# Expert slots: x and the activations turned by VectorE block transposes and SBUF-to-SBUF moves, down projection two slots behind

## Chip, cores and metric

The kernel runs on one core of a Trainium2 chip. The metric is the device time of one execution in microseconds; lower is better. The core has five engines that run their own instruction streams and meet at semaphores: TensorE (PE, with its weight loads shown as PEld), VectorE (DVE), ScalarE (ACT), GpSimd (POOL) and SyncE (SP). SP, ACT and POOL can also issue DMAs; the profile shows their sequencers as SPq, ACTq and POOLq. All DMAs of the core share 16 DMA engines.

## What is computed

One block of a transformer on x of shape (8, 256, 512): cross attention with a residual, then a mixture-of-experts feed-forward layer with a residual. The change touches only the second. Cut to what matters:

```python
x = x + attention(layernorm(x), ctx, ctx, Wq, Wk, Wv, Wfc, bfc)
h = layernorm(x)                       # 2048 tokens x 512
logits = h @ gate_w.T                  # 32 experts, top 4 of each token
w, sel = weights of the top 4, normed  # routing
large = sum_e cw[t, e] * (silu(h @ Wg[e]) * (h @ Wu[e])) @ Wd[e]        # 192 wide
small = the same with 16 shared experts (e // 2), 128 wide
x = x + large + 0.05 * small
```

## The kernel before, in words

`attention` (about the first 400 us) and `route` (to about 457 us) come first. `route` leaves tables in SBUF: every expert gets as many slots of 128 tokens as it needs, `tok` says which token a slot's row reads, `dst` where its result is added, `slot_e` which expert it is, and `slot_buf` in which of 4 weight buffers (`W`) it lies. This run has 78 slots. Both halves of an expert, the large and the small one, lie side by side: `IW` = 192 + 128 = 320 columns for gate and for up, and 384 rows for down.

`experts` then runs slot after slot. The buffers are doubled, by parity p of the slot. For slot s:

- POOL `gather` (L1429) fetches 128 rows of 544 floats from the DRAM tensor `xd` into `xg[p]`: 512 of the normed token, 32 routing weights. `add` (L1440) adds the slot's 128x512 result into `out` by an indirect accumulating DMA; each of these waits for the one before it.
- PE `transpose_x` (L1537): four 128x128 transposes of `xg` into PSUM, copied to `xT` by ACT `x_evac` (L1470). `gate_up` (L1543) has four float32 matmuls of 320 columns for gate and four for up (the profile counts each as two), with blocks of `xT` as the stationary side. ACT `silu` (L1474), DVE `gated` (L1515: two multiplications into `a`), PE `transpose_a` (L1553: three transposes), DVE `at_evac` (L1503), PE `down` (L1559: three matmuls of 512 columns), ACT `y_evac` (L1478: copies `y_ps` to `yb`, scaled by the token's routing weight `wt`).
- PE's order in a slot (`slot`, L1569): transposes of a of slot s-1, gate and up of s, transposes of x of s+1, down of s-1. ACT's order (L1485): silu of s, copy of x of s+1, copy of y of s-1. DVE's order (L1528 to L1532): `at_evac` of s-1, then `weights_of` and `gated` of s. `weights_of` (L1507) reads the expert's number from `slot_e` with a `value_load`, then copies one column of `xg` to `wt`.
- SP (L1406 to L1420) loads an expert's weights, 2 MB, into the buffer that its last slot has freed.

The first two slots and the end are written out; the rest is a loop of two slots per turn. Each engine's list is in program order, so an instruction that waits holds back all behind it on that engine.

Of the kernel before, what the change touches and what calls it, by code (L numbers as in the profile page):

```python
# [5 lines left out]
ALU = mybir.AluOpType  # L6
# [959 lines left out]
SMALL = 0.05  # L966
NW = 4
# [14 lines left out]
def route(nc, gw, gw_loaded, xs, ident, new, xd, out, tabs, wts, W, w_loaded, kept, xd_stored):  # L982
# [5 lines left out]
    with ExitStack() as ctx:  # L988
# [263 lines left out]
        def _(dve):  # L1252
# [53 lines left out]
            dve.memset(tok[:, NS:NS + 2], 0)  # L1306
            dve.memset(slot_e[:, NS:NS + 2], 0)
            dve.memset(slot_buf[:, NS:NS + 2], 0)
# [61 lines left out]
def experts(nc, ident, xd, out, tabs, wts, W, w_loaded):  # L1370
# [4 lines left out]
    with ExitStack() as ctx:  # L1375
# [5 lines left out]
        yidx = [sb(f"yidx{i}", [P, 1], U32) for i in range(2)]  # L1381
        xg = [sb(f"xg{i}", [P, XW], F32) for i in range(2)]
        wt = [sb(f"wt{i}", [P, 1], F32) for i in range(2)]
        xT = [sb(f"xT{i}", [P, C, P], F32) for i in range(2)]
        sg = [sb(f"sg{i}", [P, IW], F32) for i in range(2)]
        a = [sb(f"a{i}", [P, IP], F32) for i in range(2)]
        aT = [sb(f"aT{i}", [P, 3, P], F32) for i in range(2)]
        yb = [sb(f"yb{i}", [P, D], F32) for i in range(2)]

        xt_ps = [ps(f"xt_ps{i}", [P, 512]) for i in range(2)]  # L1390
        g_ps = [ps(f"g_ps{i}", [P, 512]) for i in range(2)]
        u_ps = [ps(f"u_ps{i}", [P, 512]) for i in range(2)]
        at_ps, y_ps = ps("at_ps", [P, 4, P]), ps("y_ps", [P, D])
# [3 lines left out]
        xt_full, xt_empty, gu_full = sem("xt_full2"), sem("xt_empty2"), sem("gu_full")  # L1397
        wt_ready = sem("wt_ready")
        sg_ready, a_ready, at_full, at_empty = sem("sg_ready"), sem("a_ready"), sem("at_full"), sem("at_empty")
# [3 lines left out]
        block = ctx.enter_context(nc.Block())  # L1403

# [22 lines left out]
        @block.gpsimd  # L1427
        def _(pool):
            def gather(s, p):  # L1429

                if not (isinstance(s, int) and s < 2):
                    pool.wait_ge(xt_full, s - 1)
                    pool.wait_ge(wt_ready, s - 1)
# [22 lines left out]
            add(0, 0)  # L1456
            n, last = count(pool)
            with pool.Fori(1, NS // 2) as i:  # L1458
                with pool.If(i < n):
                    for p in range(2):  # L1460
                        gather(i * 2 + p + 2, p)
                        add(i * 2 + p - 1, 1 - p)
            add(last + 1, 1)
            pool.wait_ge(y_added, last * DMA + 2 * DMA)
            for p in range(2):
                pool.wait_ge(x_loaded[p], n * DMA + DMA)

        @block.scalar
        def _(act):
            def x_evac(s, p):  # L1470
                act.wait_ge(xt_full, s + 1)
                act.copy(xT[p][:, :, :], xt_ps[p][:, :].rearrange("p (c t) -> p c t", c=C)).then_inc(xt_empty, 1)  # L1472
# [17 lines left out]

            x_evac(0, 0)
            slot(0, 0, first=True)
            slot(1, 1)
            n, last = count(act)
            with act.Fori(1, NS // 2) as i:
# [3 lines left out]
            y_evac(last + 1, 1)  # L1499

        @block.vector
        def _(dve):
            def at_evac(s, p):  # L1503
                dve.wait_ge(at_full, s + 1)
                dve.tensor_copy(aT[p][:, :, :], at_ps[:, 0:3, :]).then_inc(at_empty, 1)  # L1505

            def weights_of(s, p):  # L1507
# [3 lines left out]
                if not (isinstance(s, int) and s < 2):  # L1511
                    dve.wait_ge(y_empty, s - 1)
                dve.tensor_copy(wt[p][:, :], xg[p][:, bass.ds(e + D, 1)]).then_inc(wt_ready, 1)

            def gated(s, p):  # L1515
                weights_of(s, p)
                dve.wait_ge(sg_ready, s + 1)
                dve.tensor_tensor(a[p][:, 0:IL], u_ps[p][:, 0:IL], sg[p][:, 0:IL], ALU.mult)  # L1518
                dve.scalar_tensor_tensor(a[p][:, IL:IW], u_ps[p][:, IL:IW], SMALL, sg[p][:, IL:IW], ALU.mult,  # L1519
                                         ALU.mult).then_inc(a_ready, 1)  # L1520

            for p in range(2):
                dve.memset(a[p][:, IW:IP], 0.0)
            gated(0, 0)
            at_evac(0, 0)
            gated(1, 1)
            n, last = count(dve)
            with dve.Fori(1, NS // 2) as i:  # L1528
# [4 lines left out]
            at_evac(last + 1, 1)  # L1533

        @block.tensor
        def _(pe):
            def transpose_x(s, p):  # L1537
                pe.wait_ge(x_loaded[p], (s - p) * (DMA // 2) + DMA)
                for c in range(C):
                    m = pe.transpose(xt_ps[p][:, c * P:(c + 1) * P], xg[p][:, c * P:(c + 1) * P], ident[:, :])  # L1540
                m.then_inc(xt_full, 1)

            def gate_up(s, p, buf):  # L1543
                pe.wait_ge(xt_empty, s + 1)
                for ps_, g in ((g_ps, 0), (u_ps, 1)):
                    for c in range(C):
                        m = pe.matmul(ps_[p][:, 0:IW], xT[p][:, c, :],  # L1547
# [5 lines left out]
            def transpose_a(s, p):  # L1553
                pe.wait_ge(a_ready, s + 1)
                for c in range(3):
                    m = pe.transpose(at_ps[:, c, :], a[p][:, c * P:(c + 1) * P], ident[:, :])  # L1556
                m.then_inc(at_full, 1)

            def down(s, p, buf):  # L1559
                pe.wait_ge(at_empty, s + 1)  # L1560
                if not (isinstance(s, int) and s == 0):
                    pe.wait_ge(y_empty, s)
                for c in range(3):
                    m = pe.matmul(y_ps[:, :], aT[p][:, c, :],  # L1564
# [4 lines left out]
            def slot(s, p, first=False):  # L1569
                e = pe.value_load(slot_e[0:1, bass.ds(s, 1)], min_val=0, max_val=E_ - 1)  # L1570
                buf = pe.value_load(slot_buf[0:1, bass.ds(s, 1)], min_val=0, max_val=NW - 1)
                if not first:
                    transpose_a(s - 1, 1 - p)
# [6 lines left out]
            transpose_x(0, 0)  # L1580
            slot(0, 0, first=True)
            slot(1, 1)
            n, last = count(pe)
            with pe.Fori(1, NS // 2) as i:
# [3 lines left out]
            transpose_a(last + 1, 1)  # L1588
# [3 lines left out]
def build(nc, t, out):  # L1592
    xd = nc.dram_tensor("xd", (NT * P, XW), F32, kind="Internal").ap()
    with ExitStack() as ctx:
# [6 lines left out]
        tabs = (sb("tok", [P, NS + 2], U32), sb("dst", [P, NS], U32), sb("slot_e", [P, NS + 2], I32),  # L1601
                sb("slot_buf", [P, NS + 2], I32), sb("cum_i", [P, E_], I32), sb("turns", [P, 2], I32))
# [49 lines left out]
```

## Time and profile before

| | us |
|---|---|
| median of 3 runs | 1080.85 (1080.56 to 1083.21) |
| the profiled execution | 1079.25 |
| its span, first to last instruction | 1077.5 |
| attention and routing, up to the first gather of the slots | about 457.7 |
| the 78 slots, with their start and end | about 620 |

| engine | busy us | share of the span |
|---|---|---|
| PE | 1005.4 | 93% |
| PE weight loads | 651.7 | 60% |
| DVE | 415.3 | 39% |
| ACT | 374.5 | 35% |
| POOL | 298.5 | 28% |

The median is what a new time is held against. The profile is one execution, 1.75 us of which lies outside its span. Busy time leaves out what an engine's sequencer does: waits, register work and the issuing of DMAs; those stand in rows of their own, under SPq, ACTq and POOLq. In the rows further down, "x8" is a count, a number in front of it a duration, and what stands behind an arrow in brackets is what ended the idle time before the instruction.

### The profile page before, as it was taken

How to read it: one execution, taken by the hardware profiler on the slowest of the kernel's cores; microseconds unless marked ns; L12 is line 12 of the kernel's file. 1: busy time of each engine (PE TensorE's matmuls, PEld its weight loads, DVE VectorE, ACT ScalarE, POOL GpSimd, SP SyncE). 2: the span in 40 equal slices, each digit the busy share in tenths (PEclk: the TensorE clock that was granted, in tenths of full speed). 3: DMA queues.
4: the chain of work that ended last, by engine and by line, in shares of the span. 5: the costliest groups of instructions: out<-in, count | busy, mean ns of one | idle time of the engine just before them, and what ended most of it. 6: DMA issues, size and time to landing. Idle time of an engine off the chain costs nothing.

```text
span 1077.5 us, 18627 instructions
## 1 busy us (share of the span) xinstructions
PE 1005.4 (93%) x5447; PEld 651.7 (60%) x5448; DVE 415.3 (39%) x1065; ACT 374.5 (35%) x730; POOL 298.5 (28%) x395
## 2 busy tenths in 40 slices
PE   8889999999999877279999999999999999999995
PEld 6566667666665534156666666666666666666662
DVE  5587777777776627711111111111111111111110
ACT  2255454554555637812122222222222222222221
POOL 3011101011020002123434343433343434343442
PEclk9899999999999988579999999999999999999998
DMA  6163324243231118017566676766676677667433
GB/s 215 39 159 94 80 58 110 72 105 87 68 94 44 41 67 335 10 44 224 150 157 186 191 214 165 211 164 208 157 203 171 150 225 214 160 155 219 80 61 60
DMA packets 51755, 146.68 MB, mean 136 GB/s; under 512 B 9856, under 2 KB 19200, under 8 KB 47360
## 3 DMA queue, kind: packets, MB, share of 16 engines
q1 hardware_dynamic: 32016, 103.11, 29.1%
q0 software_dynamic: 17632, 42.74, 20.3%
q8 instruction: 27, 0.44, 0.2%
q10 hardware_dynamic: 2064, 0.26, 0.2%
q14 instruction: 16, 0.13, 0.0%
HBM read 100.73 MB, written 29.36 MB: 121 GB/s over the span
## 4 chain that ended last, share of the span: by engine, by line
PE 55%; DMA 1%; issue 0%; ACT 0%; POOL 0%; DVE 0%; POOLq 0%; ACTq 0%
PE y_ps L1564 18%; PE g_ps L1547 16%; PE u_ps L1547 16%; PE xt_ps L1540 3%; PE at_ps L1556 2%; DMA out_x<-yb,yidx 0%; DMA xg<-xd,gidx 0%; POOL out_x L1451 0%; ACT yb L1483 0%; ACT xT L1472 0%; ACT sg L1476 0%; DVE a L1518 0%; DVE a L1519 0%; POOL gidx L1434 0%; POOLq L1458 0%
## 5 line engine op out<-in xcount | busy, mean ns | idle before, releaser
L1564 PE MATMUL y_ps<-W,aT 128*128 x468 | 213.8, 593 | 0.8 <-DVE aT L1505 0.8
L1451 POOL DMA_INDIRECT out_x<-yb,yidx x78 | 125.3, 1606 | 296.0 <-DMA out_x<-yb,yidx 120.2
L397 ACT ACTIVATE pt<-stp 128x512 f32<-128x512 f32 x256 | 139.1, 596 | 145.2 <-PE stp L723 144.4
L518 DVE TENSOR_REDUCE mx<-s 128x2 f32<-128x512 f32 x256 | 163.7, 682 | 59.5 <-PE s L709 58.8
L1547 PE MATMUL g_ps<-W,xT 128*128 x624 | 183.2, 437 | 0.9 <-ACT xT L1472 0.9
L1547 PE MATMUL u_ps<-W,xT 128*128 x624 | 181.0, 433 | 0.0
L1547 PEld LDWEIGHTS u_ps<-W,xT 128*128 128x128 f32 x624 | 118.9, 191 | 49.8 <-issue 0.6
L1518 DVE TENSOR_TENSOR a<-u_ps,sg 128x192 f32<-128x192 f32 x78 | 27.9, 358 | 291.1 <-ACT sg L1476 291.1
L1476 ACT ACTIVATE sg<-g_ps 128x320 f32<-128x320 f32 x78 | 34.1, 437 | 305.0 <-PE u_ps L1547 305.0
L1547 PEld LDWEIGHTS g_ps<-W,xT 128*128 128x128 f32 x624 | 113.5, 192 | 39.0 <-issue 2.4
L1564 PEld LDWEIGHTS y_ps<-W,aT 128*128 128x128 f32 x468 | 82.8, 190 | 75.6 <-issue 75.6
L1505 DVE COPY aT<-at_ps 128x384 f32<-128x384 f32 x78 | 43.5, 558 | 181.2 <-PE at_ps L1556 181.2
L1483 ACT ACTIVATE yb<-y_ps,wt 128x512 f32<-128x512 f32 x78 | 53.6, 688 | 165.0 <-PE y_ps L1564 151.3
L1437 POOL DMA_INDIRECT xg<-xd,gidx x80 | 80.9, 1011 | 67.1 <-POOL gidx L1434 63.2
L709 PE MATMUL s<-kst,qst 96*128 96x256 bf16 x512 | 81.8, 274 | 11.4 <-DVE mx L518 10.4
L723 PE MATMUL stp<-qst,kst 98*128 98x256 bf16 x512 | 77.5, 273 | 3.4 <-DMA qst<-nm 3.1
L709 PEld LDWEIGHTS s<-kst,qst 96*128 96x128 bf16 x512 | 43.6, 97 | 52.5 <-DVE mx L518 26.0
L739 PE MATMUL ov<-pt,vx 128*32 128x256 f32 x1024 | 68.5, 385 | 2.0 <-ACT xo L381 2.0
L1434 POOL COPY gidx<-tok 128x1 uint32 (+1 forms) x80 | 58.4, 731 | 32.7 <-POOLq L988 22.4
L767 PE MATMUL side<-Wfc,oT 128*128 128x512 f32 x128 | 62.6, 606 | 1.5 <-ACT oT L387 1.5
L723 PEld LDWEIGHTS stp<-qst,kst 98*128 98x128 bf16 x512 | 49.1, 97 | 16.6 <-issue 5.3
L1556 PEld LDWEIGHTS at_ps<-ident,a 128*128 128x128 f32 x234 | 30.3, 141 | 43.9 <-issue 42.8
(188 smaller groups left out, 929.8 us busy)
## 6 DMA issues: line engine op xcount, KB each, us to landing
W<-in_wts SPq DMA_DIRECT2D x32, 2048.0 KB, 8.1
qst<-q SPq DMA_DIRECT2D x42, 256.0 KB, 5.0
xs<-in_x SPq DMA_DIRECT2D x8, 512.0 KB, 3.7
ctxT<-in_ctx SPq DMA_DIRECT2D x8, 512.0 KB, 4.1
out_x<-xs SPq DMA_DIRECT2D x16, 256.0 KB, 2.2
kst<-k SPq DMA_DIRECT2D x48, 64.0 KB, 2.1
xd<-xs SPq DMA_DIRECT2D x11, 256.0 KB, 2.6
qst<-nm SPq DMA_DIRECT2D x128, 2.0 KB
```

The costliest lines, as they stand in the source:

```text
L397: act.activation(pt[g % 2][:, 2 * (j % 2) + r, :, :], stp[n % STP][:, :, :], ACT.Exp, scale=DH ** -0.5).then_inc(exp_done, 1)
L518: dve.tensor_reduce(mx[j // CH % 2][:, h:2 * G:G], s1[r][:, :, :], AX.X, ALU.max)\
L709: m = pe.matmul(s1[r][:, t, :], qst[b % 2][0:ROWS_QK, head(j, r), t * P:(t + 1) * P], kst[b % 2][0:ROWS_QK, head(j, r) // C, :], start=Tru ...
L723: m = pe.matmul(stp[n % STP][:, t, :], kst[b % 2][0:ROWS_ST, head(j, r) // C, t * P:(t + 1) * P], qst[b % 2][0:ROWS_ST, head(j, r), :], st ...
L739: m = pe.matmul(ov[c * VW:(c + 1) * VW, g % 2, :], vx[b % 2][:, t, g % 2 * C + c, :], pt[(b * G + g) % 2][:, c, t, :], start=(t == 0), sto ...
L767: m = pe.matmul(side[:, :], oT[t][:, c, :], Wfc[:, c, :], start=(c == 0), stop=(c == C - 1))
L1434: pool.tensor_copy(idx[p][:, :], tok[:, bass.ds(s, 1)]).then_inc(idx_ready, 1)
L1437: pool.indirect_dma_start(xg[p][:, :], None, xd[:, :], bass.IndirectOffsetOnAxis(idx[p][:, :], 0))\
L1451: pool.indirect_dma_start(out[:, :], bass.IndirectOffsetOnAxis(yidx[p][:, :], 0), yb[p][:, :], None, compute_op=ALU.add).then_inc(y_added, ...
L1483: act.activation(yb[p][:, :], y_ps[:, :], ACT.Copy, scale=wt[p][:, :]).then_inc(y_empty, 1)
L1547: m = pe.matmul(ps_[p][:, 0:IW], xT[p][:, c, :], W[:, bass.ds(buf, 1), (2 * c + g) * IW:(2 * c + g + 1) * IW] .rearrange("p a f -> p (a f) ...
L1564: m = pe.matmul(y_ps[:, :], aT[p][:, c, :], W[:, bass.ds(buf, 1), GW + c * D:GW + (c + 1) * D].rearrange("p a d -> p (a d)"), start=(c == ...
```

## The change

On PE the seven transposes of a slot, their PSUM tiles and the two copies out of them go away. In their place:

- DVE `turn`: a VectorE transpose of `xg` (128x512), which turns each 32x32 block by itself, into `xb`; and `turn_a`: the same for `a` (128x384) into `ab`.
- ACT `x_move`: four DMAs per slot, each from 32 partitions of `xb` (2 KB a partition) to all 128 partitions of `xT` (two runs of 256 B in each). ACT `a_move`: four DMAs, each from 32 partitions of `ab` to all 128 of `aT` (384 B in each). What a transpose of blocks leaves undone is done by where the rows land, and by a new order of the weights' rows, made on the host.
- `xT` and `aT` are read by PE with a step: every second float of `xT`, every third of `aT`.
- The down projection of slot s-2 follows gate and up of slot s, and `yb` has four buffers, of which the loop uses two. The routing weight goes into `gated` (now with a second column, weight times 0.05, made by one more small DVE instruction); `y_evac` is a plain copy.
- Orders: DVE `gated(s)`, `turn_a(s)`, `turn(s+2)`. ACT `silu(s)`, `x_move(s+2)`, `y_evac(s-2)`, `a_move(s)`. PE `gate_up(s)`, `down(s-2)`. POOL `add(s-2)`, `gather(s+4)`; a gather waits for `turned`.
- Four slots instead of two are written out ahead of the loop, and the tables have four spare entries instead of two.

The core of the diff (the new orders of the first slots, the tables' sizes and the declarations of semaphores are left out):

```diff
+Q = 32
+QB = P // Q
...
+            def x_move(s, p):
+
+                act.wait_ge(turned, s + 1)
+                if not (isinstance(s, int) and s < 2):
+                    act.wait_ge(gu_full, s - 1)
+                for i in range(QB):
+                    act.dma_start(xT[p][:, :, i * Q:(i + 1) * Q, :].rearrange("m h r l -> m h (r l)"),
+                                  xb[p][i * Q:(i + 1) * Q, :]).then_inc(x_ready[p], DMA)
+
+            def a_move(s, p):
+
+                act.wait_ge(a_turned, s + 1)
+                if not (isinstance(s, int) and s < 2):
+                    act.wait_ge(slots_done, s - 1)
+                for i in range(QB):
+                    act.dma_start(aT[p][:, i * Q:(i + 1) * Q, :].rearrange("m r c -> m (r c)"),
+                                  ab[p][i * Q:(i + 1) * Q, :]).then_inc(at_ready[p], DMA)
...
             def y_evac(s, p):
                 act.wait_ge(slots_done, s + 1)
-                act.wait_ge(wt_ready, s + 1)
-                if not (isinstance(s, int) and s < 2):
+                if p < 2 and not (isinstance(s, int) and s < 2):
                     act.wait_ge(y_added, (s - 1) * DMA)
-                act.activation(yb[p][:, :], y_ps[:, :], ACT.Copy, scale=wt[p][:, :]).then_inc(y_empty, 1)
+                act.copy(yb[p][:, :], y_ps[:, :]).then_inc(y_empty, 1)
 
             def slot(s, p, first=False):
                 silu(s, p)
-                x_evac(s + 1, 1 - p)
+                x_move(s + 2, p)
                 if not first:
-                    y_evac(s - 1, 1 - p)
+                    y_evac(s - 2, p)
+                a_move(s, p)
...
             def weights_of(s, p):
 
                 e = dve.value_load(slot_e[0:1, bass.ds(s, 1)], min_val=0, max_val=E_ - 1)
                 dve.wait_ge(x_loaded[p], (s - p) * (DMA // 2) + DMA)
                 if not (isinstance(s, int) and s < 2):
-                    dve.wait_ge(y_empty, s - 1)
-                dve.tensor_copy(wt[p][:, :], xg[p][:, bass.ds(e + D, 1)]).then_inc(wt_ready, 1)
+                    dve.wait_ge(a_ready, s - 1)
+                dve.tensor_copy(wt[p][:, 0:1], xg[p][:, bass.ds(e + D, 1)]).then_inc(wt_ready, 1)
+                dve.wait_ge(wt_ready, s + 1)
+                return dve.tensor_scalar(wt[p][:, 1:2], wt[p][:, 0:1], SMALL, None, ALU.mult)
+
+            def turn(s, p):
+
+                weights_of(s, p)
+                if not (isinstance(s, int) and s < 2):
+                    dve.wait_ge(x_ready[p], moved(s - 2, p))
+                dve.transpose(xb[p][:, :].rearrange("p (h r l) -> p h l r", r=Q, l=2), xg[p][:, 0:D]).then_inc(turned, 1)
...
+            def turn_a(s, p):
+
+                dve.wait_ge(a_ready, s + 1)
+                if not (isinstance(s, int) and s < 2):
+                    dve.wait_ge(at_ready[p], moved(s - 2, p))
+                dve.transpose(ab[p][:, :].rearrange("p (j r c) -> p j c r", j=QB, c=3), a[p][:, :]).then_inc(a_turned, 1)
...
                     for p in range(2):
-                        at_evac(i * 2 + p - 1, 1 - p)
                         gated(i * 2 + p, p)
+                        turn_a(i * 2 + p, p)
+                        turn(i * 2 + p + 2, p)
...
             def gate_up(s, p, buf):
-                pe.wait_ge(xt_empty, s + 1)
+                pe.wait_ge(x_ready[p], moved(s, p))
...
             def down(s, p, buf):
-                pe.wait_ge(at_empty, s + 1)
+                pe.wait_ge(at_ready[p], moved(s, p))
...
                 pe.wait_ge(experts_ready, e + 1)
                 gate_up(s, p, buf)
-                transpose_x(s + 1, 1 - p)
                 if not first:
-                    down(s - 1, 1 - p, pe.value_load(slot_buf[0:1, bass.ds(s - 1, 1)], min_val=0, max_val=NW - 1))
+                    down(s - 2, p, pe.value_load(slot_buf[0:1, bass.ds(s - 2, 1)], min_val=0, max_val=NW - 1))
```

## Rows read from the trace of the kernel before

**Rows 1.** The chain that ended last, one slot: start us, us, what.
```profile
802.20 2.16 PE g_ps L1547 x8
804.36 2.15 PE u_ps L1547 x8
806.51 0.44 PE xt_ps L1540 x4
806.95 2.58 PE y_ps L1564 x6
809.52 0.33 PE at_ps L1556 x3
```
**Rows 2.** Windows, us: busy PE, PEld, DVE, ACT, POOL; PEclk, DMA share, GB/s.
```profile
700.00:800.00 100.00, 100.00 (x380) 63.27 (x379) 16.94 (x54) 22.70 (x40) 39.80 (x53) 1.00 0.65 176
```
**Rows 3.** Timeline of DVE and ACT in one slot: start us, us, what.
```profile
814.20 0.44 ACT L1476 ACTIVATE sg<-g_ps 128x320 f32<-128x320 f32 x1 [3.87 <-PE u_ps L1547]
...
814.67 0.36 DVE L1518 TENSOR_TENSOR a<-u_ps,sg 128x192 f32<-128x192 f32 x1 [3.72 <-ACT sg L1476]
...
814.94 0.28 DVE L1519 SCALAR_TENSOR_TENSOR a<-u_ps,sg 128x128 f32<-128x128 f32 x1
...
817.54 0.56 DVE L1505 COPY aT<-at_ps 128x384 f32<-128x384 f32 x1 [2.32 <-PE at_ps L1556]
818.55 0.15 DVE L1513 COPY wt<-xg 128x1 f32 x1 [0.46 <-issue]
```
**Rows 4.** DVE groups by line, whole span: busy us, mean ns.
```profile
L549 DVE TENSOR_TENSOR xs<-side,xs 128x512 f32<-128x512 f32 x16 | 10.8, 678 | 13.4 <-PE side L767 13.4
```
**Rows 5.** DMA issues by source line: ns min/median/max of one issue on its sequencer.
```profile
L207 SPq DMA_DIRECT2D kst<-k x42: 592/600/1603, 56.3 to 320.8; - x42
...
L221 SPq DMA_DIRECT2D qst<-nm x128: 620/632/1061, 29.8 to 372.7; - x128
...
L231 SPq DMA_DIRECT2D xd<-xs x11: 430/432/934, 160.5 to 373.4; - x11
...
L979 SPq DMA_DIRECT2D W<-in_wts x32: 337/341/813, 400.0 to 985.7; - x32
...
L1172 ACTq DMA_DIRECT2D xd<-wrow x1: 403/403/403, 446.5 to 446.5; - x1
```
**Rows 6.** Timeline of SP, six issues in a row.
```profile
56.34 3.90 SPq L207 DMA_DIRECT2D kst<-k  x6
```
**Rows 7.** Timeline of ACT around the one DMA that it issues.
```profile
446.48 0.81 ACT L1140 ACTIVATE rown<-away,number,minus 128x512 f16<-128x512 f16 x1
446.48 0.40 ACTq L1172 DMA_DIRECT2D xd<-wrow  x1
```
**Rows 8.** The chain at its end: start us, us, what.
```profile
1059.01 0.44 PE xt_ps L1540 x4
...
1062.06 0.04 ACTq L1482
...
1068.28 0.69 ACT yb L1483
```
**Rows 9.** Timeline of PE, the first slot.
```profile
462.45 1.12 PE L1540 MATMUL xt_ps<-ident,xg 128*128 128x128 f32 x4 [6.54 <-DMA xg<-xd,gidx]
...
464.44 4.63 PE L1547 MATMUL g_ps<-W,xT 128*128 x8 [0.87 <-ACT xT L1472]
```
**Rows 10.** The page: a queue (packets, MB, share), weight loads, landing of one move.
```profile
q10 hardware_dynamic: 2064, 0.26, 0.2%
...
L1564 PEld LDWEIGHTS y_ps<-W,aT 128*128 128x128 f32 x468 | 82.8, 190 | 75.6 <-issue 75.6
...
kst<-k SPq DMA_DIRECT2D x48, 64.0 KB, 2.1
```
**Rows 11.** Windows in the attention part, columns as in rows 2.
```profile
26.00:28.00 2.00, 1.99 (x11) 1.47 (x10) 1.48 (x4) 0.09 (x1) 0.00 (x0) 1.00 0.41 104
...
42.00:44.00 2.00, 0.68 (x7) 0.68 (x7) 1.70 (x4) 0.91 (x2) 0.19 (x1) 1.00 0.00 0
```

More of the change, by code:

```diff
@@ L1455, in _ @@
                 gather(s, s % 2)
-            add(0, 0)
+            gather(4, 0)
+            gather(5, 1)
+            for p in range(2):
+                add(p, p)
+                gather(p + 6, p)
             n, last = count(pool)
-            with pool.Fori(1, NS // 2) as i:
+            with pool.Fori(2, NS // 2) as i:
                 with pool.If(i < n):
                     for p in range(2):
-                        gather(i * 2 + p + 2, p)
-                        add(i * 2 + p - 1, 1 - p)
-            add(last + 1, 1)
+                        add(i * 2 + p - 2, p)
+                        gather(i * 2 + p + 4, p)
+            add(last, 2)
+            add(last + 1, 3)
             pool.wait_ge(y_added, last * DMA + 2 * DMA)
             for p in range(2):
-                pool.wait_ge(x_loaded[p], n * DMA + DMA)
+                pool.wait_ge(x_loaded[p], n * DMA + 2 * DMA)
         @block.scalar
         def _(act):
-            def x_evac(s, p):
-                act.wait_ge(xt_full, s + 1)
-                act.copy(xT[p][:, :, :], xt_ps[p][:, :].rearrange("p (c t) -> p c t", c=C)).then_inc(xt_empty, 1)
+            def x_move(s, p):
[12 more added lines that the diff above has]
+                                  ab[p][i * Q:(i + 1) * Q, :]).then_inc(at_ready[p], DMA)
             def silu(s, p):
@@ L1479, in y_evac @@
                 act.wait_ge(slots_done, s + 1)
[L1480 to L1481 removed]
+                if p < 2 and not (isinstance(s, int) and s < 2):
                     act.wait_ge(y_added, (s - 1) * DMA)
[L1483 removed]
+                act.copy(yb[p][:, :], y_ps[:, :]).then_inc(y_empty, 1)
             def slot(s, p, first=False):
                 silu(s, p)
[L1487 removed]
+                x_move(s + 2, p)
                 if not first:
[L1489 to L1491 removed]
+                    y_evac(s - 2, p)
+                a_move(s, p)
+            x_move(0, 0)
+            x_move(1, 1)
             slot(0, 0, first=True)
[L1493 removed]
+            slot(1, 1, first=True)
+            for s in range(2, 4):
+                slot(s, s % 2)
             n, last = count(act)
[L1495 removed]
+            with act.Fori(2, NS // 2) as i:
                 with act.If(i < n):
@@ L1498, in _ @@
                     slot(i * 2 + 1, 1)
-            y_evac(last + 1, 1)
+            y_evac(last, 2)
+            y_evac(last + 1, 3)
+            for p in range(2):
+                act.wait_ge(x_ready[p], n * (QB * DMA) + QB * DMA)
+                act.sem_inc(passed, 1)
         @block.vector
         def _(dve):
-            def at_evac(s, p):
-                dve.wait_ge(at_full, s + 1)
-                dve.tensor_copy(aT[p][:, :, :], at_ps[:, 0:3, :]).then_inc(at_empty, 1)
             def weights_of(s, p):
@@ L1522, in _ @@
             for p in range(2):
                 dve.memset(a[p][:, IW:IP], 0.0)
-            gated(0, 0)
-            at_evac(0, 0)
-            gated(1, 1)
+            turn(0, 0)
+            turn(1, 1)
+            for s in range(4):
+                gated(s, s % 2)
+                turn_a(s, s % 2)
+                turn(s + 2, s % 2)
             n, last = count(dve)
-            with dve.Fori(1, NS // 2) as i:
+            with dve.Fori(2, NS // 2) as i:
                 with dve.If(i < n):
@@ L1563, in down @@
                 for c in range(3):
-                    m = pe.matmul(y_ps[:, :], aT[p][:, c, :],
+                    m = pe.matmul(y_ps[:, :], aT[p][:, :, c],
                                   W[:, bass.ds(buf, 1), GW + c * D:GW + (c + 1) * D].rearrange("p a d -> p (a d)"),
@@ L1571, in slot @@
                 buf = pe.value_load(slot_buf[0:1, bass.ds(s, 1)], min_val=0, max_val=NW - 1)
-                if not first:
-                    transpose_a(s - 1, 1 - p)
                 pe.wait_ge(experts_ready, e + 1)
                 gate_up(s, p, buf)
-                transpose_x(s + 1, 1 - p)
                 if not first:
-                    down(s - 1, 1 - p, pe.value_load(slot_buf[0:1, bass.ds(s - 1, 1)], min_val=0, max_val=NW - 1))
-            transpose_x(0, 0)
+                    down(s - 2, p, pe.value_load(slot_buf[0:1, bass.ds(s - 2, 1)], min_val=0, max_val=NW - 1))
             slot(0, 0, first=True)
-            slot(1, 1)
+            slot(1, 1, first=True)
+            for s in range(2, 4):
+                slot(s, s % 2)
             n, last = count(pe)
-            with pe.Fori(1, NS // 2) as i:
+            with pe.Fori(2, NS // 2) as i:
                 with pe.If(i < n):
```

64 lines of the change are left out of this document (30 added, 34 removed).

## The prediction

> **What bounds the kernel now.** I read the chain of waits first, over a stretch in the middle of the slots: it is PE alone, group behind group with no gap, and each slot repeats the one before [rows 1]. Adding the five rows gives a period of 7.65 us: 4.31 for gate and up, 2.58 for down, 0.44 for the transposes of x, 0.33 for those of a. The window of 100 us says the same from another side: PE is busy through all of it at a clock of 1.00, ACT for 22.7 us, DVE for 16.9, and the DMA engines for 0.65 of it [rows 2]. 78 slots by 7.65 are 597 us of the 620 that the slots take; the rest is start and end. So PE is the bound here, and nothing else is near it in busy time. But busy time leaves out the issuing of DMAs, and it says nothing of how long an engine's list is when its waits fall in series. Both matter for this change.
>
> **What is removed.** The transposes leave PE: 0.44 + 0.33 = 0.77 us of a slot [rows 1], 60 us over 78 slots, and PE's own slot becomes 6.88 us. The copies on ACT and DVE that emptied their PSUM tiles go too; they lay beside PE's work, so they are worth nothing by themselves. If PE stays the bound, the gain is those 60 us less what start and end lose.
>
> **What is added on ACT, and the order it stands in.** ACT now issues eight DMAs a slot, and its list is silu(s), x_move(s+2), y_evac(s-2), a_move(s). x_move(s+2) waits for turn(s+2), which on DVE stands behind gated(s) and turn_a(s), and gated(s) waits for silu(s). So ACT starts the silu, then stands still until DVE has done the whole row of work that hangs on it, and only then issues. Nothing of that can slide into the next slot, because silu(s+1) is queued behind a_move(s). The loop through ACT is therefore a sum:
>
> - From the start of the silu to the start of gated 0.47, and gated itself 0.55 (814.20 to 814.67 to 815.22) [rows 3]: 1.02.
> - A hand-over of about 0.08, and turn_a on 128x384. No transpose stands in the trace of before. The nearest row is the copy of the same tile from PSUM, 0.56 [rows 3]. I take that; at half its rate it would be 1.1.
> - turn(s+2): the register load, 0.46 between the copy of aT and that of wt [rows 3]; the copy of wt 0.15, its twin with 0.05 another 0.15, hand-overs 0.09; the transpose of 128x512. The nearest row is a 128x512 instruction at 0.68 [rows 4], which I take (double at the high end, a little less at the low one). Sum 1.53.
> - Waits on ACT's sequencer, two before the moves, at 0.04 and some gap [rows 8]: 0.1.
>
> That is 3.3 us until x_move may issue. Then four issues, y_evac (its 0.69 us run beside the issues that follow it), and four more. What is one issue? The rows give two prices [rows 5]. Moves whose two sides lie on the same count of partitions, or which go to or from DRAM, cost 0.34 to 0.43 us of the sequencer, and the one that ACT issues itself 0.40. Moves from SBUF to SBUF with another count of partitions on each side cost 0.60 to 0.63, and six of them in a row took 3.90 us, so 0.65 apiece with the gap [rows 5, 6]. Here 32 partitions go to 128, which is the second kind. I take 0.65, 5.2 us for eight; the ends are 0.39 (the cheapest row, with its gap) and 0.70. That ACT's sequencer is held by an issue is read from the row of its own, which lies under a running ACTIVATE of 0.81 us [rows 7]: it runs beside a compute instruction already started, but takes 0.40 us of the sequencer. It hides an ACTIVATE, not itself. The waits and the loop between these parts come to some 0.3.
>
> ACT's slot is so 3.3 + 5.2 + 0.3 = **8.8 us**. It exceeds PE's 6.88, and it also exceeds the 7.65 of before. The bound moves from PE to ACT, and the slot grows by 8.79 - 7.65 = 1.14 us, 89 us over 78 slots. At 0.55 an issue with its gap it would be 8.0; at 0.70, and with DVE's transposes at half rate, 10.4.
>
> **What hides and what does not.** gate_up(s+2) needs x_move(s+2) landed: 5.9 us after the silu for the last issue and 2.1 for the landing [rows 10], 8.0 in all, while PE reaches it only at the end of down(s-1), some 11 us after the silu. A load of weights in flight may add some microseconds to a landing, and 3 are there. The down projection runs two slots behind and has more. y_evac(s-2) is late by the moves ahead of it (5.9 us after the silu), but down(s-1), which needs y_ps empty, comes at about 8.8. Scatter and gather on POOL hang on y_evac and have two slots. The new steps in the reading of xT and aT fall on weight loads, which take 0.19 each under matmuls that are spaced by 0.27 (gate, up) and 0.43 (down) [rows 1, 10]; no row shows a load with a step. Cover is 0.08 and 0.24 on each. If gate and up's 16 loads took 0.38, PE's slot would be 8.6, still under ACT's.
>
> The Trainium skill, "SBUF — State Buffer" (the note on lines of 16 bytes), says that reads stay at full rate while at least two land in each 16-byte line. Every second float has two in a line, every third has fewer on the average, so by the page the down projection's loads slow down and those of gate and up do not. The trace of before has no such row. A load of down has room to more than double, so by the page too the sum would stay.
>
> **Start and end.** At the start PE's first matmul began 2.0 us after the first gather landed (462.45 to 464.44) [rows 9]. Now turn, four issues and a landing stand there: 0.15 + 0.15 + 0.09 + 0.68 + 2.6 + 2.1 = 5.8, plus waits, 4 us more. At the end before, from the last silu (at 1059.05, when gate and up ended [rows 8]) to the end of the span were 18.5 us, of which the last 9.2 begin with the last copy of y at 1068.28 [rows 8]. Now the last down waits for the whole ACT slot and a landing: 8.7 + 2.1 + 2.6 = 13.4, plus the same 9.2, 22.6: 4 us more. Together 8.3.
>
> **The sum.** The profiled span is 1077.5; 1077.5 + 89 + 8.3 = 1174.8. The profiled execution lies 1.75 us over its span and the median of the runs 1.6 over that, which brings it to 1178.
>
> **Rival 1: PE stays the bound (faster).** If ACT issues these moves at the price of its own row, 0.40 and 0.05 of gap [rows 5, 7], ACT's slot is 8.79 - 8 x 0.20 = 7.19; at the 0.34 of the weights' loads it is 6.7, and PE's 6.88 decides. The time is 1080.85 - 78 x (0.46 to 0.77) + 8.3, 1029 to 1053. For it: the only issue ever made by ACT in this trace is at 0.40. Against it: that one goes to DRAM, and SP's to DRAM are at 0.43, so the engine makes little difference and the kind much. The turning point is ACT's slot at 7.54, an issue of 0.44 without the gap.
>
> **Rival 2: the DMA engines become the bound (slower still).** Now they are busy 0.65 x 7.65 = 5.0 us a slot [rows 2]. A slot adds 4 x 256 packets of 256 B and 4 x 128 of 384 B, 1536 in all. Prices from both sides: 128 B packets, 0.2% of 16 x 1077.5 us over 2064, some 17 ns [rows 10]; 512 B packets, 0.41 of 16 engines for 2 us at 104 GB/s, which is 13.1 us over 406 packets or 32 ns [rows 11]. At 25 ns, 1536 / 16 x 25 = 2.4 us, sum 7.4: under ACT's 8.8, over PE's 6.88. So even if ACT were quick, the DMA engines would be near the limit. They pass ACT when a packet costs over 40 ns; at 45 the slot is 9.3, and the time 1080.85 + 78 x 1.65 + 8.3 = 1218; at 64 it is 11.1, and 1359. For it: three queues at once on the same engines, and loads of weights whose packets are large.
>
> The Trainium skill speaks for this rival: "DMA: Bandwidth & Descriptors" (Specifications) wants at least 512 B in a transfer for line rate and says that smaller ones are read, modified and written. The trace's 17 ns for 128 B are less than the 32 for 512 B, so here a small packet has not shown such a price; none of those went to SBUF in this pattern.
>
> **Rival 3: PE's clock falls.** With ACT as the bound PE idles 1.9 of 8.8 us. At the low level the same eight matmuls took 4.63 us instead of 2.15 [rows 1, 9], a slot would be about 14 and the time about 1560. Against it: in a stretch with PE busy 0.68 of 2 us the clock was still 1.00 [rows 11].
>
> **Chances and range.** ACT as the bound, 1130 to 1215: 0.64. ACT as the bound with cheaper issues, 1055 to 1130: 0.05. Rival 1: 0.17. Rival 2: 0.12, about half of it under 1260. Rival 3: 0.02. The range 1050 to 1260 leaves out most of rival 1, half of rival 2 and rival 3, about 0.2 of the chance when the edge of rival 1 is counted in. Differences of 0.3% (3 us) are about what a measurement of this kernel can tell. Faster than that by 0.19, the same 0.02, slower 0.79.
>
> **What would show it.** Right: in the profile after, the chain of waits runs through ACTq with issues of about 0.6 us, eight a slot; the period is about 8.8; PE idles some 1.9 us before its matmuls at clock 1.00; silu starts late against the end of gate and up. x_move starts about 3.3 us after the silu. Rival 1 would show PE without gaps and silu right behind u_ps; rival 2 landings of 6 us and more, PE waiting for the moves while ACT is idle, and a DMA share near 1. The prediction is wrong first if an issue on ACT is much cheaper than 0.6 us, next if the transposes on DVE are far from 0.6.

## The result and the profile after

The changed kernel takes 1260.8 us (median of 4 runs, 1259.0 to 1262.3) against 1081.3 for the kernel before: a ratio of 1.167, with a 95% interval of 1.163 to 1.170. The direction was that of the forecast, and so was the new bound, ACT's sequencer. The size was not: 1178 had been forecast, and the time lies 0.8 us above the range of 1050 to 1260. The profiled execution has a span of 1256.9 us, 179.4 more than before.

First the windows (us: busy PE, PEld, DVE, ACT, POOL; PEclk, DMA share, GB/s), the line that answers to [rows 2], and the page's chain that ended last, by engine and by line:

```profile
700.00:800.00 100.00, 78.86 (x219) 48.27 (x220) 23.80 (x62) 10.47 (x21) 30.18 (x40) 0.91 0.75 186
```
```profile
ACTq 32%; DVE 9%; issue 8%; DVEq 5%; DMA 3%; ACT 3%; PE 3%; POOL 0%; POOLq 0%
ACTq L1489 16%; ACTq L1498 15%; DVE xb L1552 4%; DVEq L1539 4%; ACT sg L1503 3%; DMA xT<-xb 2%; DVE a L1560 2%; PE g_ps L1592 1%; DVE a L1558 1%; DVE wt L1543 1%; PE u_ps L1592 1%; DVE ab L1568 1%; DVE wt L1545 0%; DMA out_x<-yb,yidx 0%; DVEq L1543 0%
```

PE, which was busy for all of such a window, is now busy for 79 of 100 us, and its clock is no longer at 1.00 throughout. ACT, by its busy time, does almost nothing: 10 us of 100. Yet the chain runs through ACT's sequencer: the issues of x_move (L1489) and a_move (L1498) are a third of the span. One slot of that chain, start us, us, what; it takes the place of [rows 1]:

```profile
926.44 0.45 ACT sg L1503
...
927.00 0.42 DVE a L1558
927.42 0.27 DVE a L1560
...
927.82 0.09 DVE ab L1568
...
927.95 0.31 DVEq L1539
...
929.15 0.72 DVE xb L1552
929.90 0.63 ACTq L1489
930.56 0.64 ACTq L1489
931.23 0.64 ACTq L1489
931.89 0.64 ACTq L1489
932.79 0.56 ACTq L1498
933.38 0.62 ACTq L1498
934.03 0.62 ACTq L1498
934.69 0.63 ACTq L1498
935.42 0.45 ACT sg L1503
```

From silu to silu it is 8.98 us, and PE is nowhere in it. ACT starts the silu, waits 3.46 us for DVE's series, issues four moves in 2.63, starts the copy of y, issues four more in 2.53, and only then comes to the next silu.

The new instructions on their own (ns min/median/max of one), which answer to [rows 5] and [rows 10]; the windows 907 to 918 and 927 to 935, one beside a load of weights and one without; and the queue that carries the moves:

```profile
L1489 ACTq DMA_DIRECT2D xT<-xb x244: 629/636/1168, 605.6 to 1195.3; - x122
...
L1498 ACTq DMA_DIRECT2D aT<-ab x247: 560/625/1764, 599.9 to 1198.0; - x124
...
L1592 PEld LDWEIGHTS g_ps<-W,xT x491: 193/197/338, 602.8 to 1199.9; 128*128 128x128 f32 x164
...
L1603 PEld LDWEIGHTS y_ps<-W,aT x372: 250/251/338, 600.0 to 1198.7; 128*128 128x128 f32 x186
```
```profile
907.00:918.00 11.00, 6.94 (x22) 4.02 (x20) 2.89 (x8) 1.02 (x2) 4.20 (x6) 1.00 0.94 274
927.00:935.00 8.00, 7.73 (x24) 4.82 (x23) 2.35 (x6) 0.59 (x1) 1.39 (x3) 1.00 0.51 104
```
```profile
q10 hardware_dynamic: 134032, 36.61, 14.2%
```

An issue costs what the prediction took. The longest are two to three times that: the four issues of a that start at 912.42, beside a load of weights, took 3.92 us in place of 2.53. There the DMA engines are nearly full (0.94 of them busy, against 0.51 in the quiet window), and the landing becomes long too. The same chain around such a load, issued at 906.92:

```profile
910.84 0.64 ACTq L1489
...
911.51 7.12 DMA xT<-xb
...
918.77 4.63 PE g_ps L1592 x8
923.40 3.02 PE u_ps L1592 x8
...
926.44 0.45 ACT sg L1503
```

A move that lands in 2.3 us when no load is about (below) took 7.1. PE stood still for 2.7 us and then did gate and up mostly at the low level of its clock (0.59 granted between 918.77 and 926.42), 7.65 us in place of 4.31.

Where the 179.4 us are: the first silu of the slots starts at 476.54 and the last at 1226.85, so a slot takes 750.3 / 77 = 9.74 us on the average. In the kernel before it was 471.57 to 1059.05, 7.63. That is 162.8 us. The start grew by 5.0 (471.57 to 476.54), the end, from the last silu to the end of the span, from 18.4 to 30.0, by 11.6.

### The profile page after: what moved, and what is told of

It reads as the page before. It is cut to its first block, busy times and chain, and to the rows that moved or that the text cites. A ratio compares the mean times of both kernels' runs of the same rounds, so it can differ in the third digit from the quotient of the medians.

```text
span 1256.9 us, 18519 instructions
## 1 busy us (share of the span) xinstructions
PE 1027.6 (82%) x4897; PEld 650.0 (52%) x4898; DVE 498.4 (40%) x1227; ACT 320.3 (25%) x651; POOL 300.8 (24%) x399
## 3 DMA queue, kind: packets, MB, share of 16 engines
q10 hardware_dynamic: 134032, 36.61, 14.2%
## 4 chain that ended last, share of the span: by engine, by line
ACTq 32%; DVE 9%; issue 8%; DVEq 5%; DMA 3%; ACT 3%; PE 3%; POOL 0%; POOLq 0%
ACTq L1489 16%; ACTq L1498 15%; DVE xb L1552 4%; DVEq L1539 4%; ACT sg L1503 3%; DMA xT<-xb 2%; DVE a L1560 2%; PE g_ps L1592 1%; DVE a L1558 1%; DVE wt L1543 1%; PE u_ps L1592 1%; DVE ab L1568 1%; DVE wt L1545 0%; DMA out_x<-yb,yidx 0%; DVEq L1543 0%
## 5 line engine op out<-in xcount | busy, mean ns | idle before, releaser
L1603 PE MATMUL y_ps<-W,aT 128*128 x468 | 244.8, 663 | 89.3 <-ACT yb L1509 89.0
L1592 PE MATMUL g_ps<-W,xT 128*128 x624 | 215.7, 496 | 79.9 <-DMA xT<-xb 78.2
L1558 DVE SCALAR_TENSOR_TENSOR a<-u_ps,wt,sg 128x192 f32<-128x192 f32 x78 | 32.5, 417 | 539.9 <-ACT sg L1503 524.9
L1592 PEld LDWEIGHTS g_ps<-W,xT 128*128 128x128 f32 x624 | 134.2, 221 | 172.9 <-issue 145.2
L1603 PEld LDWEIGHTS y_ps<-W,aT 128*128 128x128 f32 x468 | 116.9, 261 | 190.8 <-issue 189.0
L1592 PE MATMUL u_ps<-W,xT 128*128 x624 | 184.5, 439 | 0.0
L1509 ACT COPY yb<-y_ps 128x512 f32<-128x512 f32 x78 | 45.7, 586 | 463.1 <-issue 373.5
L1592 PEld LDWEIGHTS u_ps<-W,xT 128*128 128x128 f32 x624 | 126.0, 202 | 49.5 <-issue 6.2
L1568 DVE STREAM_TRANSPOSE ab<-a 128x384 f32<-128x384 f32 x78 | 54.4, 697 | 6.9
L1552 DVE STREAM_TRANSPOSE xb<-xg 128x512 f32<-128x512 f32 x80 | 56.6, 707 | 0.0
```

Source lines behind the costliest of these rows:

```text
L1552: dve.transpose(xb[p][:, :].rearrange("p (h r l) -> p h l r", r=Q, l=2), xg[p][:, 0:D]).then_inc(turned, 1)
L1592: m = pe.matmul(ps_[p][:, 0:IW], xT[p][:, c // 2, :, c % 2], W[:, bass.ds(buf, 1), (2 * c + g) * IW:(2 * c + g + 1) * IW] .rearrange("p a ...
L1603: m = pe.matmul(y_ps[:, :], aT[p][:, :, c], W[:, bass.ds(buf, 1), GW + c * D:GW + (c + 1) * D].rearrange("p a d -> p (a d)"), start=(c == ...
```

## The experiments

Two theories stood against each other. The first: ACT's list in series is the bound, by time of issue and by the wait for DVE. The second: the DMA engines are, by what the moves put on them. Each run changes one of the two things and leaves the other. Line numbers are those of each run's own kernel.

**Another order on ACT, same work.**

```diff
                 silu(s, p)
-                x_move(s + 2, p)
+                if not (isinstance(s, int) and s == 0):
+                    a_move(s - 1, 1 - p)
                 if not first:
                     y_evac(s - 2, p)
-                a_move(s, p)
+                x_move(s + 2, p)
...
+            a_move(last + 1, 1)
```

> The changed kernel with another order on ACT: silu(s), a_move(s-1), y_evac(s-2), x_move(s+2), where it was silu(s), x_move(s+2), y_evac(s-2), a_move(s). No work is taken away. Theory (ACT's list in series is the bound: it stands still 3.4 us for DVE and then issues 5.3 us): four issues now fill the wait for DVE, so ACT's slot falls from 8.98 us to about 3.45 + 2.65 + 0.3 = 6.4, PE's 6.88 decides again outside loads of weights, and the time falls to between 1060 and 1120. Rival (the DMA engines are the bound): the same packets are moved, so a slot stays above 9 and the time above 1200.

Measured: 1245.8 us, a ratio of 1.152 (1.149 to 1.156). The bet on the time was lost, and both theories with it in their plain form. The timeline shows why (start us, us, engine, line, what, and in brackets the idle time before it), with the chain's landing after it:

```profile
907.77 0.44 ACT L1503 ACTIVATE sg<-g_ps 128x320 f32<-128x320 f32 x1 [3.94 <-PE u_ps L1594]
907.85 2.52 ACTq L1498 DMA_DIRECT2D aT<-ab  x4
...
910.50 0.35 SPq L981 DMA_DIRECT2D W<-in_wts  x1
...
914.65 0.44 ACT L1503 ACTIVATE sg<-g_ps 128x320 f32<-128x320 f32 x1 [3.41 <-PE u_ps L1594]
914.71 5.46 ACTq L1498 DMA_DIRECT2D aT<-ab  x4
...
919.70 4.79 PE L1605 MATMUL y_ps<-W,aT 128*128 x6 [5.08 <-DMA aT<-ab]
```
```profile
909.75 9.80 DMA aT<-ab
```

From 907.77 to 914.65 a slot takes 6.88 us: PE is the bound, as the first theory says, and the wait for DVE is covered by the four issues. But the load of 2 MB that SP issues at 910.50 makes the moves of a land 9.8 us after their last issue, stretches the next four issues from 2.5 to 5.5 us, and holds PE for 5 us; the down projection that follows runs at the low level of the clock, 4.79 us in place of 2.58. The silu after that comes at 928.84, 14.2 us later. So the order took ACT all but out of the chain (6% of the span, from 32%), and the loads ate what it gave. The old order had hidden most of this: with ACT late anyway, a late landing cost little, as the two runs without loads below show.

**The loads of weights taken away.**

```diff
-                    load_expert(sp, wts, W, w_loaded, i, p)
+                    sp.dma_start(W[:, p, 0:4], wts[bass.ds(i * NW + p, 1)].rearrange("e p n -> (e p) n")[:, 0:4])\
+                        .then_inc(w_loaded[p], DMA)
```

> The changed kernel, with the 28 loads of expert weights inside the loop cut to four floats a row (2 MB to 2 KB): the later experts run with old weights, so part of the computation is changed. Theory (a load of 2 MB in flight delays landings and stretches issues, 1.6 us on the slots it meets): all slots fall to about 9.0 us, and the time to 1257 - 78 x 0.7 = 1200, plus or minus 10; PE's clock stays at 1.00. Rival (the slow slots come from the order of waits, not from the loads): the mean slot stays at 9.7 and the time near 1260.

Measured: 1225.1 us, a ratio of 1.134 (1.132 to 1.137), 36 us under the changed kernel where 60 had been expected. The slow slots beside loads are gone, but the slots did not all fall to 9.0: they alternate between 8.98 and 9.6. The moves land fast (the page's last column, us to landing), and the chain shows the second slot of a loop turn:

```profile
xT<-xb ACTq DMA_DIRECT2D x320, 64.0 KB, 2.3
aT<-ab ACTq DMA_DIRECT2D x312, 48.0 KB, 2.0
```
```profile
914.00 0.45 ACT sg L1504
...
915.28 0.89 DVEq L1540
...
916.94 0.71 DVE xb L1553
917.68 0.63 ACTq L1490
...
922.53 0.63 ACTq L1499
...
923.70 0.45 ACT sg L1504
```

From 914.00 to 923.70 are 9.7 us. Two things are longer than in the slot shown of the changed kernel: the register load of the expert's number on DVE (0.89 us where it is 0.31 in the other slot), and the turn of ACT's loop, 0.54 us from the end of the last issue at 923.16 to the silu, where the other slot has 0.11. The second weighs more: the wait for DVE grows by only 0.2, from 3.46 to 3.68. So ACT's list alone, with no load about, is 9.3 us on the average (716 us from the first silu at 477.06 to the last, by 77). PE's clock was still 0.95 between 600 and 1000 us, so that part of the expectation, 1.00, was wrong too. PE is busy for 332 of these 400 us, and the gaps before down, up to 2.6 us, all end with ACT's copy of y.

**x moved by one issue.**

```diff
-                for i in range(QB):
-                    act.dma_start(xT[p][:, :, i * Q:(i + 1) * Q, :].rearrange("m h r l -> m h (r l)"),
-                                  xb[p][i * Q:(i + 1) * Q, :]).then_inc(x_ready[p], DMA)
+                act.dma_start(xT[p][:, :, :, :].rearrange("m h r l -> m (h r l)"),
+                              xb[p][:, :]).then_inc(x_ready[p], DMA)
```

> The changed kernel with x_move as one DMA from 128 partitions of xb to the same 128 of xT, same 256 KB, in place of four from 32 partitions; the rows land in the wrong places, so the output is changed. Theory (issue time on ACT): three issues and the difference in kind go, 2.65 to about 0.43 us, so ACT's slot is 8.98 - 2.2 = 6.8 and the time 1075 to 1130. Rival (bytes moved are the bound): 256 KB a slot stay, the time stays above 1200.

Measured: 1186.9 us, a ratio of 1.099 (1.093 to 1.105); 74 us under the changed kernel, which is above the range of the first theory and under that of the second. The same 256 KB went out, in 0.51 us of issuing in place of 2.65. Away from loads the slots take 6.9 us, PE's own, and 7.5 in turn; beside loads the chain shows the late landing again:

```profile
L1492 ACTq DMA_DIRECT2D xT<-xb x54: 512/512/513, 612.8 to 1093.8; - x54
```
```profile
910.30 9.24 DMA xT<-xb
...
919.78 2.42 PE g_ps L1595 x8
```

Here the 256 KB have only 8 packets of 2 KB on each DMA engine, and still they land 9.2 us after the issue. The number of its own small packets is not what makes a landing late.

**Same partitions on both sides.**

```diff
-                    act.dma_start(xT[p][:, :, i * Q:(i + 1) * Q, :].rearrange("m h r l -> m h (r l)"),
-                                  xb[p][i * Q:(i + 1) * Q, :]).then_inc(x_ready[p], DMA)
+                    act.dma_start(xT[p][:, :, :, :].rearrange("m h r l -> m (h r l)")[:, i * P:(i + 1) * P],
+                                  xb[p][:, i * P:(i + 1) * P]).then_inc(x_ready[p], DMA)
```

> The changed kernel with x_move as four DMAs of 64 KB each from 128 partitions of xb to the same 128 of xT (512 B a partition); the rows land in the wrong places, so the output is changed. It measures what one issue costs when both sides have the same partitions. Theory (other counts of partitions on the two sides make the issue dear): an issue of x_move falls from 0.64 us to 0.43, the slot by 0.8 and the time to about 1190. Rival (from SBUF to SBUF is what is dear): the issue stays at 0.6 and the time near 1250.

Measured: 1241.6 us, a ratio of 1.150 (1.147 to 1.153). One issue, ns min/median/max:

```profile
L1489 ACTq DMA_DIRECT2D xT<-xb x252: 512/622/1482, 600.4 to 1194.3; - x126
```

The rival holds in the main: 0.62 at the median, with the same partitions on both sides. Over the whole trace the first of the four takes 0.51 and the three behind it 0.62, against 0.63 and 0.64 in the changed kernel. So the count of partitions is worth 0.12 on the first issue and 0.01 to 0.02 on the others; the rest of the price, over the 0.34 to 0.43 of a transfer to or from DRAM, comes with a move from SBUF to SBUF or with standing right behind another issue, which no run tells apart. The prediction had grouped the rows by the count, which gave the right price for a mostly wrong reason. The 0.16 us a slot are some 12 of the 19 us gained; the rest was not taken apart.

**Both together: ACT's new order and no loads.**

> The reordered kernel with the 28 loads of weights inside the loop cut to four floats a row: the later experts run with old weights, so part of the computation is changed. Theory (with ACT's order mended, only the loads in flight keep a slot above PE's 6.88 us): all slots at 6.88 to 7.0, the time 1035 to 1050. Rival (the packets of the moves alone keep landings late): slots of 8 us and more remain.

Measured: 1067.1 us, a ratio of 0.989 (0.986 to 0.992). It is the only version under the kernel before, and it leaves the loads out; it is 17 us above the upper end of what had been expected. PE is the bound in one slot of two (6.88); the other slot takes 7.5 to 7.8, since the x moves land just after PE wants them:

```profile
904.80 2.63 ACTq L1490 DMA_DIRECT2D xT<-xb  x4
...
911.09 2.42 PE L1595 MATMUL g_ps<-W,xT 128*128 x8 [0.31 <-DMA xT<-xb]
```
```profile
906.79 4.16 DMA xT<-xb
```

The last x move lands 4.2 us after its issue, though no load is about; in the changed kernel's own order it took 2.3. So the rival holds for a part: the kernel's other small transfers make a landing late as well. Whether it is the moves of a just ahead, or the scatter that POOL issues at 905.8, was not taken apart. DVE's register load is not the cause here, it takes 0.31 in both slots. What bounds this kernel is a loop over two slots that goes from the silu at 901.33 through DVE's series, the x moves, their landing and gate and up to the silu at 915.7: 14.4 us, 7.2 a slot, which is more than PE's 6.88.

Against the 1245.8 with loads this says that the loads in flight cost that kernel 179 us. In the changed kernel's own order they cost 36.

**The loads in pieces.** Same bytes, in four DMAs of 512 KB. The first two are under way together; by the counts that SP waits for, the third goes when both have landed and the fourth when the third has. The packets change too, from 16 KB to 4 KB:

```diff
+WC = 4
...
-                    load_expert(sp, wts, W, w_loaded, i, p)
-                    arrived(i if p else i - 1, (p - 1) % NW)
+                    for k in range(WC):
+                        if k > 1:
+                            sp.wait_ge(w_loaded[p], i * (WC * DMA) + DMA - (WC - k) * DMA)
+                        n = WW // WC
+                        sp.dma_start(W[:, p, k * n:(k + 1) * n],
+                                     wts[bass.ds(i * NW + p, 1)].rearrange("e p n -> (e p) n")[:, k * n:(k + 1) * n])\
+                            .then_inc(w_loaded[p], DMA)
+                        if k == 0:
+                            arrived(i if p else i - 1, (p - 1) % NW)
```

With ACT's new order:

> The reordered kernel (ACT: silu(s), a_move(s-1), y_evac(s-2), x_move(s+2)), and each load of 2 MB of weights inside the loop issued as four of 512 KB, the third and fourth only when the two before them have landed. Same work and same bytes. Theory (two bounds in turn: ACT's series in the old order, and in the new one the landings of the moves, 9 to 10 us where a load of weights shares the DMA engines with them): a piece delays a landing by 1.3 us at most, which fits in the slack, so most slots take 6.9 to 7.5 us and the time falls to 1040 to 1090. Rival (the DMA engines are short of throughput over the whole stage): pacing changes nothing, the time stays at 1220 to 1250.

Measured: 1153.7 us, a ratio of 1.068 (1.063 to 1.072). Pacing gave back 92 of the 179 us, more than the rival allows, less than the theory had. Whether the waits between the pieces did it or the smaller packets, the run does not tell apart. The DMA engines are now busy for 0.89 of the time:

```profile
600.00:1000.00 400.00, 346.68 (x1024) 222.09 (x1023) 109.78 (x282) 48.12 (x94) 140.47 (x188) 0.96 0.89 221
```

By the mean slot of 8.41 us that is 7.5 us of work for them in every slot, above PE's 6.88. So the rival, that the DMA engines are short over the whole stage, is right about the best that pacing could reach: with all the moves and the loads, a slot of about 7.5 us against the 7.65 of the kernel before. With ACT's old order:

> The changed kernel with its own order on ACT, and the loads of weights inside the loop in four pieces of 512 KB, the third and fourth waiting for the two before. Theory (ACT's series alone gives 9.27 us a slot, the loads add 0.44): the loads' part goes, the time is 1215 to 1235, no better than with the loads taken away (1225). Rival (the loads are the main cost of the change): the time falls well under 1200.

Measured: 1233.9 us, a ratio of 1.144 (1.139 to 1.149), within the range expected: 27 of the 36 us that the loads cost there. With the new order and eight pieces:

> As the reordered kernel with paced loads, with eight pieces of 256 KB (2 KB a partition) in place of four of 512 KB. Theory: a piece delays a landing by only 0.7 us, so the time is equal or a little lower than with four pieces, by 0 to 15 us. Rival: the waits between pieces make the load itself too slow, weights arrive late, PE waits for them and the time is higher.

Measured: 1275.3 us, a ratio of 1.182 (1.177 to 1.187). The rival holds: the chain is now the pieces themselves, issued one after the other every 2.6 to 4.9 us,

```profile
699.40 4.04 DMA W<-in_wts
...
703.59 3.27 DMA W<-in_wts
```

and PE waits up to 12.9 us at a time for weights.

**One part of the change alone.** Only a is turned by VectorE and moved, with the down projection two slots behind; x stays with PE. ACT's slot:

```diff
                 silu(s, p)
-                x_move(s + 2, p)
+                x_evac(s + 1, 1 - p)
+                if not (isinstance(s, int) and s == 0):
+                    a_move(s - 1, 1 - p)
                 if not first:
                     y_evac(s - 2, p)
-                a_move(s, p)
```

> One part of the change alone: a is turned by VectorE and moved by four DMAs, with the down projection two slots behind, while x is turned by PE and copied by ACT as in the kernel before. ACT's order is silu(s), copy of x(s+1), a_move(s-1), copy of y(s-2), so that nothing on it waits for DVE's new work. Theory (PE is the bound unless ACT's series or a landing beside a load of weights is longer): ACT needs 0.5 + 0.6 + 0.6 + 2.65 + 0.6 = 5.0 us, PE 7.65 - 0.33 = 7.32, a landing has some 8 us of room and 512 small packets a slot instead of 1536: most slots at 7.32, some more beside loads, the time 1055 to 1085, near or under the kernel before. Rival (any move beside the loads is late, as in the reordered kernel): slots of 10 us and more beside each load, the time 1130 and above.

Measured: 1119.7 us, a ratio of 1.034 (1.030 to 1.037). That lies between the two expectations. Most slots take 7.38, where 7.32 had been worked out; the 40 us over the kernel before lie beside loads, where a slot goes up to 15. The chain there has the moves of a, and also the scatter and the gather:

```profile
835.74 6.39 DMA aT<-ab
...
861.89 7.28 DMA out_x<-yb,yidx
...
879.40 8.33 DMA xg<-xd,gidx
```

And the same with the loads in four pieces:

> As the kernel with a alone turned by VectorE and moved, with the loads of weights inside the loop in four paced pieces of 512 KB. Theory: if loads in flight still make landings late there, pacing takes most of it away, and the time is 1055 to 1070. Rival (weights then arrive late, as with eight pieces): the time is above that of the kernel without pacing.

Measured: 1084.7 us, a ratio of 1.004 (1.001 to 1.007), 15 us above the upper end of what had been expected. It comes level with the kernel before, and not under it. PE has 0.27 us less to do in a slot, and the slots beside the pieces lose it again (7.66 us on the average). No version that does all the work was faster than the kernel before.

## Why the prediction was wrong in size

**What bounds the kernel now.** Right: PE alone, 7.65 us a slot.

**What is removed.** Right. Without the moves' lateness PE's slot is 6.88, as the reordered kernel shows between loads.

**ACT's list.** The mechanism was right, step by step, and this term of the sum was the one most short: 8.79 against 8.98 and about 9.6 in turn, 9.3 on the average. The eight issues were put at 5.2 and are 5.15, gaps included. The wait for DVE was put at 3.3 us and is 3.46 in one slot and 3.67 in the other; the transposes of 128x384 and 128x512, taken at 0.56 and 0.68, are 0.70 and 0.71, and the register load, taken from [rows 3] at 0.46 with what stood before it, is 0.89 by itself in the second slot. "The waits and the loop", put at some 0.3, are 0.37 and about 0.8, of which the turn of the loop alone is 0.54. Half a microsecond by 77 slots is 39 us.

**What hides and what does not.** This step failed in its mechanism. It gave a landing 3 us more beside a load of weights, called it covered and put the cost of the loads at nothing. The landing grew by 5 to 8 us (7.1 in the changed kernel, 9.2 and 9.8 in two of the runs, against 2.0 to 2.3), issues grew with it, and PE's clock fell after the gap. Taking the loads away in the changed kernel gave 34 us of span. The trace of before had hints that were not read: a load of 2 MB lands in 8.1 us at the median, the scatter's landing went up to 8.7 us at a median of 4.9, and while a load is in flight the DMA engines are nearly full, 0.96 against the mean of 0.65:

```profile
706.00:708.00 2.00, 2.00 (x10) 1.34 (x9) 0.45 (x2) 0.92 (x2) 1.20 (x3) 1.00 0.96 410
```

**Start and end.** Put at 4 and 4 us, measured 5.0 and 11.6. The copies of y of the last two slots stand behind ACT's loop, and the loop's nine empty turns, 5.3 us in all, had been left out. POOL has nine as well, 4.1 us, which stand ahead of the last two scatters, and the chain that ended last runs through these. The three last down projections took 4.6 to 5.3 us, at the low level of the clock, where 2.6 had been put for the last.

Together: 39.5 + 34.3 + 8.3 = 82.1 us, the whole of 1256.9 - 1174.8 between the two spans. The first two terms are split by the run without loads.

**Rival 1**, cheap issues on ACT: refuted. ACT pays 0.63 for a move from SBUF to SBUF, as SP does.

**Rival 2**, the DMA engines: its price per packet was about right. The queue's row gives 0.142 x 16 x 1256.9 / 134032 = 21 ns a packet where 25 had been taken, and 0.77 of the time between 600 and 1000 us by 9.74 is 7.5 us a slot where 7.4 had been worked out. It was asked the wrong question. A mean under ACT's 8.8 was taken as room, while the loads come in bursts, one every 2.4 slots, and what counts is whether a move that somebody waits for falls into one. Its signs did show beside loads: between 600 and 1200 us a late move of x ended PE's idle time 24 times, 52 us in all. And the same 7.5 is above PE's 6.88, so the rival's mean does bind once ACT's order is mended. The rule of the Trainium skill that was weighed there ("DMA: Bandwidth & Descriptors", Specifications, at least 512 B for line rate) is not borne out by the packet: 21 ns for 256 and 384 B against 32 ns for 512 B [rows 11]. By the byte the direction agrees: the queue's 36.61 MB in that time are 13 B a ns of one engine, against 16 for the packets of 512 B. Whether anything is read, modified and written no run here shows.

**Rival 3**, the clock: it happened in part. The clock is 0.91 in the window shown, and the low level showed after gaps in which PE waited for ACT or for a landing, as at 918.77. PE was busy for 602 us between the first and the last silu, where 77 slots at 6.88 are 530; with ACT as the bound this fell for the greater part into time in which PE would have idled. The row brought against it [rows 11] is one of the attention part and did not carry over.

The steps in reading xT and aT: a load with every second float takes 0.197, with every third 0.251, against 0.19 [rows 10]. This agrees with the Trainium skill, "SBUF — State Buffer" (the note on lines of 16 bytes), in its order of sizes. Neither reached its cover, and the groups keep their length.

What stays open: why the register load on DVE takes three times as long in the second slot of a turn in the changed kernel, and not in the reordered ones (0.31 at the median in both slots), and in which order an engine serves the queues when a 2 MB load and a small move are both waiting. The runs show the delay, 9.2 us even for 8 packets an engine, not its rule.

## What to carry to other kernels

Busy time does not show an engine that only issues DMAs and waits. When work moves from the bound engine to DMAs, write down the issuing engine's whole list for one turn, waits and loop included, and look for a wait that stands ahead of independent issues: here another order of three lines would have freed ACT. Then ask of each new transfer that somebody waits for how long it takes beside the largest transfer in the kernel, not on the average; a share of 0.65 of the DMA engines was no room, since it came in bursts of 0.96. Ask the mean as well, against the slot that is hoped for and not against the present one: 7.5 us of DMA work fit under ACT's 8.8 and not under PE's 6.88. And a series that is too long can hide the next one: the reordered kernel gained 15 us, not the 140 and more that had been expected, because the landings stood right behind.

## What the runs showed of the hardware

- A DMA issued by ACT or SP from SBUF to SBUF takes 0.51 to 0.64 us of its sequencer at the median: with the same partitions on both sides 0.51 for the first of a row and 0.62 for the others, from 32 to 128 partitions 0.56 to 0.63 and 0.62 to 0.64. To or from DRAM it is 0.34 to 0.43 [rows 5]. Beside a load of 2 MB four issues took 5.5 us in place of 2.5.
- A move of 48 or 64 KB within SBUF lands in 2.0 or 2.3 us alone, in up to 4.5 in the reordered kernel without loads, behind the moves of a and beside the scatter, and in up to 7.1 (64 KB) and 9.8 (48 KB) in the chains beside a load whose packets are 16 KB. Four pieces of 512 KB with 4 KB packets took half of that cost away in the reordered kernel; eight pieces of 256 KB followed each other every 2.6 to 4.9 us, too slow for the experts.
- VectorE's transpose of 32x32 blocks of float32 with a spread destination took 0.71 us for 128x512 and 0.70 for 128x384, so the narrower one, with its step of three, was no cheaper.
